# Attention and routed experts on one core: when GpSimd splits the maxima, empties its queue, and when one block is normed

**Trace summary.** How to read it: one execution, slowest core, us unless ns; L and a number is a source line. 1 busy time by engine, 2 the same in 40 slices (tenths; PEclk the granted TensorE clock), 3 DMA queues, 4 the chain that set the end, 5 groups by cost and what they waited for, 6 DMA issues and landing times. The chain is left out here.

```text
span 1316.4 us, 21801 instructions
## 1 busy us (share of the span) xinstructions
PE 1221.1 (93%) x7525; PEld 596.2 (45%) x7525; DVE 1111.1 (84%) x2620; ACT 767.4 (58%) x1096; POOL 253.5 (19%) x375
## 2 busy tenths in 40 slices
PE   7997899999999999999999999999967479999995
PEld 4552233333333333323333333333245279999995
DVE  4999899899899899988998998999059858888885
ACT  3552166666666676667677666667835635444541
POOL 2435001201201201201112112011123401111211
PEclk9996599999999999999999999999987789999998
DMA  5685252212112122122122121031148633333320
GB/s 178 177 212 139 39 60 54 59 40 54 49 50 54 35 64 54 32 66 55 33 65 53 35 65 30 10 106 40 30 122 253 213 113 100 113 106 113 124 92 16
DMA packets 99933, 108.64 MB, mean 83 GB/s; under 512 B 18668, under 2 KB 88687, under 8 KB 99824
## 3 DMA queue, kind: packets, MB, share of 16 engines
q1 hardware_dynamic: 96208, 98.79, 28.4%
q0 software_dynamic: 3616, 8.47, 1.8%
HBM read 72.92 MB, written 40.26 MB: 86 GB/s over the span
## 5 line engine op out<-in xcount | busy, mean ns | idle before, releaser
L638 ACT ACTIVATE probs<-scores 128x1024 f32<-128x1024 f32 (+3 forms) x640 | 539.3, 896 | 294.8 <-PE scores L475 294.3
L747 DVE TENSOR_REDUCE part_max<-ring 128x1 f32<-128x512 f32 x768 | 478.5, 683 | 25.0 <-PE ring L515 24.6
L515 PE MATMUL ring<-k_stack,q_stack 96*128 96x512 bf16 (+3 forms) x1280 | 402.1, 363 | 6.4 <-DVE scratch L729 0.9
L475 PE MATMUL scores<-q_stack,k_stack 99*128 99x512 bf16 (+3 forms) x1280 | 339.9, 350 | 10.3 <-DMA q_stack<-max_rows 7.8
L495 PE MATMUL out_p<-probs,v_s 128*17 128x512 f32 (+3 forms) x2560 | 296.2, 535 | 0.5 <-POOL probs L814 0.3
L515 PEld LDWEIGHTS ring<-k_stack,q_stack 96*128 96x128 bf16 x1280 | 114.2, 97 | 305.2 <-DVE part_max L747 147.0
L741 DVE CUSTOM_DVE_ANT_0 scratch<-ring,mask_s 128x384 f32<-128x384 f32 (+2 forms) x384 | 196.5, 554 | 34.8 <-PE ring L515 31.7
L475 PEld LDWEIGHTS scores<-q_stack,k_stack 99*128 99x128 bf16 x1280 | 112.8, 98 | 185.2 <-issue 57.9
L814 POOL TENSOR_SCALAR_AFFINE_SELECT probs<-probs 128x512 f32<-128x512 f32 x128 | 81.1, 634 | 396.7 <-ACT probs L638 380.6
L1432 PE MATMUL psY<-w_hi,h_hi 128*128 128x256 f32 x320 | 91.4, 286 | 0.0
L1434 PE MATMUL psY<-w_hi,h_lo 128*128 128x256 f32 x320 | 90.3, 282 | 0.0
(11 more groups left out here) (136 smaller groups left out, 1262.1 us busy)
## 6 DMA issues: line engine op xcount, KB each, us to landing
w_whole<-w SPq DMA_DIRECT2D x16, 1024.0 KB, 7.4
q_stack<-pieces_d SPq DMA_DIRECT2D x192, 64.0 KB, 2.9
k_stack<-pieces_d SPq DMA_DIRECT2D x168, 64.0 KB, 3.0
o_d<-o_s SPq DMA_DIRECT2D x32, 256.0 KB, 2.4
slots_d<-no_row SPq DMA_DIRECT2D x8, 650.0 KB, 6.3
xe<-slots_d SPq DMA_DIRECT2D x7, 650.0 KB, 4.5
xin<-x SPq DMA_DIRECT2D x8, 512.0 KB, 4.8
pieces_d<-hi SPq DMA_DIRECT2D x32, 128.0 KB, 3.4
```

Of the source, the lines that this page charges most:

```text
L475: last = nc.tensor.matmul(scores[p][:, hh, off:CHUNK], k_stack[i][0:KROWS, kb // TPC, j, kb % TPC * P:(kb % TPC + 1) * P], q_stack[i][0:KR ...
L515: last = nc.tensor.matmul(slot[:, h * w:(h + 1) * w], q_stack[i][0:SROWS, qt // TPC, j + h, qt % TPC * P:(qt % TPC + 1) * P], k_stack[i][0 ...
L638: nc.scalar.activation(probs[n % NPROB][:, 2 * p:2 * p + 2, off:CHUNK], scores[p][:, :, off:CHUNK], ACT.Exp, scale=SCALE).then_inc(exp_don ...
L747: nc.vector.tensor_reduce(part_max[:, qt, j, t:t + 1], ring[m % 3][:, 0:w], axis=AX.X, op=ALU.max).then_inc(ring_read, 1)
```

**Timings so far.**

| what | value |
|---|---|
| median of three runs | 1312.67 us |
| the profiled execution | 1318.13 us |
| its span | 1316.4 us |
| PE (TensorE matmul) busy | 1221.1 us (93%) |
| DVE (VectorE) busy | 1111.1 us (84%) |
| ACT (ScalarE) busy | 767.4 us (58%) |
| POOL (GpSimd) busy | 253.5 us (19%) |
| DMA, mean | 83 GB/s |
| granted TensorE clock | 0.953 |

**Task.**

```
qkv = x @ W_qkv + b_qkv              # 16 heads of 16
q, k = rope(q), rope(k)
att = softmax(where(causal, q @ k.T / sqrt(16), -1e9))
x = layernorm(x + (att @ v) @ W_proj + b_proj)
probs = softmax(x @ gate_w.T)        # 8 experts, each token goes to the best one
h = relu(tokens_of_e @ w1[e] + b1[e])    # at most 640 tokens for each expert, 1024 hidden
y = (h @ w2[e] + b2[e]) * prob
out = layernorm(x + y)               # a token beyond an expert's capacity gets y = 0
```

**Change tried.** There are three parts. GpSimd splits chunk 3's maxima before the mask of the same step, and the SP queue sends each of the three rows once the operation that writes it is done (after 1, 3 and 4 of the 4 operations). GpSimd waits for its sends and drains after each expert but the last, and drains once before the first. In the last expert VectorE norms block 3 before it combines block 4.

```diff
+        PIECE_CUT = (1, 3, 4)
...
             def load_max(c, i, uses):
 
-                sp.wait_ge(max_cut[c], N_CUT * uses)
-                for pc in range(NPIECE):
+                for pc, cut in enumerate(PIECE_CUT):
+                    sp.wait_ge(max_cut[c], N_CUT * (uses - 1) + cut)
                     sp.dma_start(q_stack[i][SROWS + pc:SROWS + pc + 1, c], max_rows[c][pc][:]).then_inc(max_loaded[c], 16)
...
                 for n, (first, stop) in enumerate(PLAN):
+                    turns = [(u + m // NRING, m % NRING) for m in range(first, stop) if isinstance(ITEMS[m % NRING], int)]
+                    for v, k in turns:
+                        if ITEMS[k] == NCH - 1 and v < UNITS:
+                            cut_maxima(NCH - 1, v, k)
                     if n in DIAG:
                         mask(u, n)
-                    for m in range(first, stop):
-                        v, k = u + m // NRING, m % NRING
-                        if isinstance(ITEMS[k], int) and (v < UNITS or k == TURN_AT[0]):
+                    for v, k in turns:
+                        if ITEMS[k] != NCH - 1 and (v < UNITS or k == TURN_AT[0]):
                             cut_maxima(ITEMS[k], v, k if v < UNITS else 0)
...
             for blk in range(NBLK):
+                if last and blk == NBLK - 1:
+                    norm(e, i, blk - 1)
                 combine(e, i, blk)
-                if blk:
+                if blk and not (last and blk == NBLK - 1):
                     norm(e, i, blk - 1)
...
+        def clear_queue(e, i):
+            pool.wait_ge(sent[i], 16 + 16 * NBLK * (e // 2 + 1))
+            pool.drain()
+
+        pool.drain()
         for k in range(0, E // 2 - 1):
             for i in range(2):
                 expert(2 * k + i, i)
+                clear_queue(2 * k + i, i)
         expert(E - 2, 0)
+        clear_queue(E - 2, 0)
         expert(E - 1, 1)
```

**Estimate beforehand.** In attention TensorE and VectorE were taken as nearly full, so gains come only where both idle, at the seven handovers. Handovers 4.5 + last send 0.8 + closing clean-up 0.6 = 5.9 us, giving 1306.8 us, range 1301.8 to 1310.3.

**Outcome.** The kernel now needs 0.89% less time.

| kernel | median, us | lowest to highest, us | runs |
|---|---|---|---|
| before | 1313.48 | 1312.29 to 1315.44 | 5 |
| after | 1301.64 | 1301.18 to 1302.62 | 5 |

The ratio is 0.9911, with a 95% interval of 0.9896 to 0.9925: 11.8 us less, and the time lies just under the predicted range (1301.8 to 1310.3).

A forecast was written before the change was run, and what follows sets the result against it.

The forecast's parts named there:

- the term for what lies behind the last send: End of the program: of 8.0 us behind the last send, about 1.4 is landing; earlier drains were counted to save 0.6 us.
- its two figures for attention: Attention handovers: 0.6 us for each of six, 3.6 us, plus half of the seventh's 2.6 us; entered as 4.5 us.
- the wait for the rows of maxima would go: Attention handovers: earlier split and sends put the last row out 2.1 us earlier, more than the wait, so it goes.
- the later mask would not hold TensorE back: Attention handovers: the delayed mask ends at about 255.25, TensorE needs it at about 255.4, so it just fits.
- the handover where one row took 3.7 us to land: Seventh attention handover, with the longest wait: half of its 2.6 us counted as gain, because its slow landing may stay.
- My list of waits: Attention: TensorE's waits for the rows of maxima, 6.1 us in 7 waits, the longest 2.6 us.
- The last send was to start 0.8 us earlier: Last expert: block 3's norm moves into the wait for block 4's matmuls; last send at about 1306.65, not 1307.44.
- The side on which I saw the danger: Later mask delays output matmuls 1 us in each of eight units, drains add 1 us: 1316 us; slower given 0.04.

**Why the prediction was wrong.**

**The main cause.** The kernel became 11.8 us faster, and half of that, 5.9 us, is GpSimd's drain at the very end of the program (the DRAIN instruction with which each engine ends). It took 6.35 us with all other engines done, and takes 0.45 us since GpSimd drains after every expert but the last. With these drains alone the closing drain was 0.45 us and the time 1306.09 us against 1314.08 us; with the waits alone, without a drain, the closing drain stayed at 6.354 us and the time at 1314.68 us against 1314.11 us. With one drain ahead of the experts alone it was 3.32 us, and the time 1311.69 us against 1314.08 us. So the closing drain takes about 0.08 us for each of GpSimd's DMAs since the last drain, though all of them have landed by then, and the added drains move this to where GpSimd idles.

**The step that failed** is the term for what lies behind the last send, 0.6 us in the sum, where 5.9 us went away. I saw 8.0 us there, took 1.4 us for the landing, wrote that the trace doesn't show what the rest is, and counted 0.6 us for it without a reason for the size. That earlier drains might shorten it was right. The trace did show what the rest is: a drain is not counted as busy and stands in neither the groups nor the timeline, but it stands under its own line, with 6354 ns. With 5.9 us in its place the sum would have been 11.2 us, 1301.5 us. The sum has a slip too: its two figures for attention, 3.6 and 1.3 us, make 4.9 us and went in as 4.5 us.

The Trainium skill's page PSUM — Partial Sum Buffer, section Engine vs sequencer instructions, says that "drain waits for the engine to go fully idle". Taken alone, that rule would lead one to expect a short drain where all sends have landed; here the closing drain stands behind the wait for all of them and took 6.35 us, with earlier waits added too. What GpSimd still does or waits for in it, no run here shows.

**The handovers.** In attention TensorE waited for the rows of maxima at each of the seven passages from one unit of four heads to the next. I said that the wait for the rows of maxima would go, at 0.6 us each, and that the later mask would not hold TensorE back. The wait went: 0.52 us in each of seven, 3.6 us. The mask did hold TensorE back, by 0.12 us: I let it end 0.15 us before the output matmuls, but in the trace they start 0.24 us behind its end, 2.88 us after the negated maxima in place of 2.76 us. The 0.52 us are what is left after that. Splitting earlier alone and sending the rows one by one alone each removed all seven waits (the distance from one unit's first negated maxima to its second, over the handover, fell from 30.28 to 29.76 and to 29.62 us), as either gains 1.0 to 1.2 us of lead against a wait of about 0.6 us. Sending them one by one alone is the better of the two, because the mask stays where it was; by the distances, leaving the split in its place would save 7 x 0.14 = 1.0 us more in the kernel after, an estimate that was not run. I counted 1.3 us for the handover where one row took 3.7 us to land in the trace of before. That was a figure between two cases: from the trace of before to that of after 4.1 us are gained there (33.89 to 29.76), but two of the four traces of kernels that still send the rows late had no such landing, and there it would be 0.5 us. The Trainium skill's page DMA: Bandwidth & Descriptors, section Anatomy of one DMA — SWDGE (gpsimd) path, states a fixed cost of about 2.0 us for a DMA issued by GpSimd, most of it the wait for the target's write receipt. The sends by GpSimd took 2.4 us to land at the end, near that; the rows of maxima, 4 KB each, go by the SP queue, another path, and ordinarily took 1.6 to 1.7 us.

**A wait that I left out.** My list of waits began at 200 us. The rows of the first unit are awaited too, for 1.7 us at 155 us, and 0.5 us of it is left: 1.2 us. Only sending the rows one by one does this; with the earlier split alone the wait stayed at 1.7 us. The granted clock was still low there (0.61 in the mean of 150 to 165 us of before), and the length of the first unit's first chunk varied by up to 1 us between traces with the same wait.

**The end of the last expert.** The last send was to start 0.8 us earlier; measured from the expert's first send it starts 0.81 us earlier (9.89 to 9.08 us), and in the six traces of kernels with the old order there it did not move (9.88 or 9.89 us).

**The sum.** 5.9 + 3.6 + 1.2 + 0.8 = 11.5 us, against 11.8 us (9.9 to 13.7) measured. The 0.3 us left is within the interval; late landings that no longer reach TensorE would be of that sign, but their mean size was not measured. The side on which I saw the danger, a mask that holds the output back by 1 us, came about at 0.12 us.

**What to carry to other kernels.**

GpSimd's closing drain stood behind everything and took about 0.08 us for each of its DMAs since the last drain; where GpSimd idles anyway, drain there, as waiting for the sends alone did nothing. Look up the drains under their own lines when a span goes on after the last instruction. Where a small transfer ends last before a stage, some lead beyond its ordinary landing is worth more than the wait shown, since it also takes up landings that are somewhat late. Two ways to get that lead do not add, so take the one that puts nothing else later: here the reordering cost 0.12 us in each handover, and sending each row when it was made cost nothing.

**What the runs showed of the hardware.**

- A drain of GpSimd took 6.354 us after 77 of its DMAs, the same in all five traces without an added drain, 3.318 us after 42, and 0.446 to 0.458 us after 5; VectorE's own closing drain takes as long, 0.45 us. The closing drains started only after a wait for all sends, and waits added earlier changed nothing (6.354 us). The drain ahead of the experts, after 37, took 5.43, 5.02 and 5.01 us in three traces, about 2 us more than the rate of 0.08 us for each gives; why is open.
- A row of maxima of 4 KB landed in 1.6 to 1.7 us, but the latest of each trace took 3.1 to 4.3 us. In two traces a late one stood at the fourth handover, where TensorE's idle time of 2.6 and 2.8 us was followed by a lower granted clock: in the trace of before it was 1.00 until 563.6 us and 0.62 in the mean of the next 3.4 us, and the handover cost 3.6 us more than an ordinary one, for 2.0 us more waiting.
- After idle times of 0.6 us at the handovers the granted clock stayed at 1.00 (552 to 565 us of the kernel with the drains alone).
